# Graph network with edge gathers on one core: a second tile fetched row by row in the two convolution passes, partly by ScalarE, from byte addresses

**Profile.** One profiled execution on the slowest core, in us unless ns is written; L12 is line 12 of the kernel. 1 busy time (PEld: TensorE's weight loads), 2 busy tenths in 40 slices (PEclk: granted clock), 3 DMA queues, 4 the chain that ended last, 5 costly groups with the idle time before them and its releaser, 6 DMA issues. The chain is left out here.

```text
span 12093.8 us, 203118 instructions
## 1 busy us (share of the span) xinstructions
PE 9511.2 (79%) x34164; PEld 6794.4 (56%) x34164; DVE 7489.2 (62%) x15604; ACT 4880.9 (40%) x11020; POOL 9065.8 (75%) x9632
## 2 busy tenths in 40 slices
PE   6877777777777888899999999977777777777777
PEld 4555555555555555566666666655555555555555
DVE  5544444444444555566666666667777777777777
ACT  3333333333333344444444444444444444444444
POOL 7777777777777777777777777767777777777776
PEclk9999999999999655555555555555555555555555
DMA  3222222222222222222222222222222222222222
GB/s 99 47 48 48 48 50 48 49 49 48 50 48 48 67 52 51 52 57 55 57 56 56 57 56 57 56 53 53 52 54 54 53 54 53 53 54 53 54 53 56
DMA packets 615602, 652.08 MB, mean 54 GB/s; under 512 B 446920, under 2 KB 447401, under 8 KB 613946
## 3 DMA queue, kind: packets, MB, share of 16 engines
q0 software_dynamic: 306528, 471.44, 18.7%
q1 hardware_dynamic: 256342, 144.36, 5.1%
q10 hardware_dynamic: 51712, 27.54, 0.8%
HBM read 604.73 MB, written 39.43 MB: 53 GB/s over the span
## 5 line engine op out<-in xcount | busy, mean ns | idle before, releaser
L1350 PE MATMUL ps_pre<-w_e,conv_hid 97*128 97x96 f32 x12896 | 3271.2, 433 | 1133.2 <-DVE conv_part L639 1119.9
L1350 PEld LDWEIGHTS ps_pre<-w_e,conv_hid 97*128 97x128 f32 x12896 | 2877.1, 327 | 1878.1 <-issue 1270.2
L1350 PE MATMUL ps_pre<-last_w_q,last_hid 128*128 128x96 f32 x6448 | 1628.5, 432 | 1103.6 <-issue 489.3
L1350 PEld LDWEIGHTS ps_pre<-last_w_q,last_hid 128*128 128x128 f32 x6448 | 1439.9, 327 | 1489.3 <-issue 731.0
L621 ACT ACTIVATE conv_part<-ps_pre 128x384 bf16<-128x384 f32 x1736 | 815.8, 470 | 3498.6 <-DVE ps_pre L680 3494.9
L279 POOL DMA_INDIRECT early_got<-p_rows,early_idx x1612 | 1522.7, 945 | 513.9 <-issue 452.9
L645 PE MATMUL ps_win<-conv_part,conv_hot 128*112 128x288 bf16 x6448 | 1906.1, 446 | 1.5 <-DVE conv_part L639 1.4
L279 POOL DMA_INDIRECT early_got<-h_rows,early_idx x1612 | 1521.8, 944 | 511.3 <-issue 470.2
L279 POOL DMA_INDIRECT early_got<-in_x_rows,early_idx x1612 | 1524.2, 946 | 495.9 <-issue 445.7
L279 POOL DMA_INDIRECT last_got<-p_rows,early_idx x1581 | 1493.0, 944 | 481.9 <-issue 421.0
L279 POOL DMA_INDIRECT conv_got<-h_rows,early_idx x1581 | 1491.8, 944 | 481.9 <-issue 437.4
(11 more groups left out here) (255 smaller groups left out, 10734.6 us busy)
## 6 DMA issues: line engine op xcount, KB each, us to landing
conv_got<-in_x_rows SPq DMA_DIRECT2D x3968, 0.4 KB
conv_got<-h_rows SPq DMA_DIRECT2D x3968, 0.4 KB
last_got<-p_rows SPq DMA_DIRECT2D x3968, 0.4 KB
conv_row<-ea_parts SPq DMA_DIRECT2D x372, 84.5 KB
last_row<-ea_parts SPq DMA_DIRECT2D x372, 84.5 KB
early_got<-in_x_rows,early_idx POOLq DMA_INDIRECT x1612, 2.5
early_got<-h_rows,early_idx POOLq DMA_INDIRECT x1612, 2.5
early_got<-p_rows,early_idx POOLq DMA_INDIRECT x1612, 2.5
```

The lines of the kernel that those rows point to most:

```text
L1350: mm = pe.matmul(ps["pre"][q % 2][:, t * C:(t + 1) * C], hid[q % 2][0:P if last else C1, t * P:(t + 1) * P], w_q[j % U][:, c * C:(c + 1) * ...
```

**Timings so far.**

| | before |
|---|---|
| median of 3 runs | 12096.75 us (12095.92 to 12102.89) |
| the profiled execution | 12095.76 us, span 12093.8 us |
| TensorE busy | 9511.2 us, 79% |
| GpSimd busy | 9065.8 us, 75% |
| VectorE busy | 7489.2 us, 62% |
| ScalarE busy | 4880.9 us, 40% |
| DMA, mean rate | 54 GB/s over the span |

**Computes.**

```python
def _gine_conv(x, src, dst, e, W1, b1, W2, b2):
    msg = jax.nn.relu(x[src] + e)
    agg = jax.ops.segment_sum(msg, dst, num_segments=x.shape[0])
    h = x + agg
    h = jax.nn.relu(h @ W1 + b1)
    h = jax.nn.relu(h @ W2 + b2)
    return h

# first layer
e = jax.nn.relu(edge_attr @ W_l0 + b_l0) @ W_l1 + b_l1
h = jax.nn.relu(_gine_conv(x, src, dst, e, W00, b00, W01, b01))
h = jax.nn.relu(_gine_conv(h, src, dst, e, W10, b10, W11, b11))
x = _layernorm(x + h, axis=-1)

# second layer
node_feat = _mlp(x, W_node, b_node, g_node, beta_node)
edge_feat = _mlp(edge_attr, W_edge, b_edge, g_edge, beta_edge)
message = jnp.concatenate([x[row], x[col], edge_feat], axis=1)
message = _mlp(message, W_msg, b_msg, g_msg, beta_msg)
agg = jax.ops.segment_sum(message, col, num_segments=node_feat.shape[0])
x = _layernorm(x + agg + node_feat, axis=-1)
```

**Modification.** In conv0 and conv1 a second tile, tile 25 of slab 2, leaves GpSimd. SyncE fetches 80 of its rows, and ScalarE the other 48, three at the end of each of sixteen chunks, with addresses loaded twelve at a time. The first hand-fetched tile moves to place 25 of slab 3, in all passes. The addresses of these rows, for all iterations, are multiplied by the row's 384 bytes once at the start and kept in HBM; the row DMAs then use byte views of the table and of the buffer. SyncE loads up to 16 addresses at a time and not 8. The last pass keeps one hand-fetched tile.

```diff
-BATCH = 8
-HAND = [(V - 1, 15, ((1, 0, 48), (2, 48, 88), (3, 88, 128)))]
-HAND_OF = {"conv0": 1, "conv1": 1, "last": 1}
+BATCH = 16
+HAND = [(V - 1, T - 1, ((1, 0, 32), (2, 32, 80), (3, 80, P))), (V - 2, T - 1, ((0, 0, 48), (1, 48, 80)))]
+HAND_OF = {"conv0": 2, "conv1": 2, "last": 1}
+ROW_BYTES = {"conv0": 384, "conv1": 384, "last": 384}
+ACT_TILE, ACT_FROM, ACT_ROWS, ACT_CHUNKS, ACT_LOADS = 1, 80, 3, range(1, 17), 12
+SPARE = 2
...
+            def load_hand_nodes(self, sp):
+                for n, (slab, t, _) in zip(self.hand_n, HAND):
+                    src = a["src_t"].rearrange("(k v) p t -> k v p t", v=V)[:, slab, :, t:t + 1]
+                    sp.dma_start(n[:].rearrange("k (p i) -> k p i", i=1), src, allow_slow_non_contiguous=True).then_inc(early["handin"], 16)
+
+            def hand_places(self, v, sem):
+                v.wait_ge(early["handin"], 16 * len(HAND))
+                for n in self.hand_n:
+                    v.tensor_scalar(n[:], n[:], float(4 * C), None, ALU.mult).then_inc(sem, 1)
...
                 def load_hand(sp, h, k):
-                    slab, t, _ = HAND[h]
-                    sp.dma_start(hand_i[h][:].rearrange("o (p i) -> o p i", i=1),
-                                 a["src_t"][bass.ds(k * V + slab, 1), :, t:t + 1],
-                                 allow_slow_non_contiguous=True).then_inc(s[f"hand_idx{h}"], 16)
+                    sp.dma_start(hand_i[h][:], hand_at[h:h + 1, bass.ds(k * P, P)]).then_inc(s[f"hand_idx{h}"], 16)
+
+                def store_hand_places(sp):
+                    sp.wait_ge(s["hand_made"], len(HAND))
+                    for h, n in enumerate(prep.hand_n):
+                        sp.dma_start(hand_at[h:h + 1, :].rearrange("o (k p) -> (o k) p", p=P), n[:]).then_inc(s["hand_kept"], 16)
+                    for x in (h1_all, p_all):
+                        sp.dma_start(x[NPAD:NPAD + 1, :], ones[0:1, 0:C]).then_inc(s["hand_kept"], 16)
+                    sp.wait_ge(s["hand_kept"], 16 * (len(HAND) + 2))
...
+                        to = got[slab][:].bitcast(U8)
                         for at in range(lo, hi, BATCH):
-                            _, nodes = nc.values_load_multi_w_load_instructions(
-                                hand_i[h][0:1, at:at + BATCH], engines=(mybir.EngineType.SP,), min_val=0, max_val=NPAD - 1,
+                            end = min(at + BATCH, hi)
+                            _, places = nc.values_load_multi_w_load_instructions(
+                                hand_i[h][0:1, at:end], engines=(mybir.EngineType.SP,), min_val=0, max_val=4 * C * (NPAD - 1),
...
-                            for p, node in zip(range(at, at + BATCH), nodes):
-                                sp.dma_start(got[slab][p:p + 1, t * C:(t + 1) * C], table[bass.ds(node, 1), :]).then_inc(s[f"hand{h}"], 16)
+                            for p, place in zip(range(at, end), places):
+                                sp.dma_start(to[p:p + 1, 4 * t * C:4 * t * C + ROW_B],
+                                             bytes_of[bass.ds(place, ROW_B)].unsqueeze(0)).then_inc(s[f"hand{h}"], 16)
...
+                def act_rows(act, k, q):
+
+                    if HANDS <= ACT_TILE:
+                        return
+                    slab, t, _ = HAND[ACT_TILE]
+                    if q == 0:
+                        load_act_places(act, k)
+                    if q not in ACT_CHUNKS:
+                        return
+                    n = (q - ACT_CHUNKS[0]) * ACT_ROWS
+                    at = ACT_FROM + n
+                    if n == 0:
+                        act.wait_ge(s["act_idx"], 16 * (k + 1))
+                        act.nop(nofuse=True)
+                        if not opening(k):
+                            act.wait_ge(s["add"], Q * (k - 1) + NC_ * slab + t // CH + 1)
+                            act.nop(nofuse=True)
+                    if n % ACT_LOADS == 0:
+                        _, places_act[0] = nc.values_load_multi_w_load_instructions(
+                            hand_act[0:1, at:at + ACT_LOADS], engines=(mybir.EngineType.Activation,), min_val=0, max_val=4 * C * (NPAD - 1),
+                            skip_runtime_bounds_check_because="src names rows of the table, and the padding its last one")
+                    to = got[slab][:].bitcast(U8)
+                    for p in range(at, at + ACT_ROWS):
+                        place = places_act[0][(p - ACT_FROM) % ACT_LOADS]
+                        act.dma_start(to[p:p + 1, 4 * t * C:4 * t * C + ROW_B],
+                                      bytes_of[bass.ds(place, ROW_B)].unsqueeze(0)).then_inc(s[f"hand{ACT_TILE}"], 16)
...
                     plan += [(2, lambda k, q: second_part(act, q, q % 2, Q * k + q)), (1, message)]
                     if last:
                         plan += [(1, lambda k, q: square_message(act, q, q % 2, Q * k + q, left(k, q)))]
+                    plan += [(0, lambda k, q: act_rows(act, k, q))]
```

More of the change, by code:

```diff
@@ L21 @@
 I32 = mybir.dt.int32
+U8 = mybir.dt.uint8
 ALU = mybir.AluOpType
@@ L219, in gnn_kernel @@
         fits = sb("fits", [1, 1], I32)
+        hand_act = sb("hand_act", [1, P], I32)
         hand_i = [sb(f"hand_i{h}", [1, P], I32) for h in range(len(HAND))]
@@ L250, in gnn_kernel @@
         slab_sum = sb("slab_sum", [C, S])
-        h1_rows = nc.dram_tensor("h1_rows", (NPAD, C), F32, kind="Internal").ap()
-        p_rows = nc.dram_tensor("p_rows", (NPAD, C), F32, kind="Internal").ap()
+        h1_all = nc.dram_tensor("h1_rows", (NPAD + 1, C), F32, kind="Internal").ap()
+        p_all = nc.dram_tensor("p_rows", (NPAD + 1, C), F32, kind="Internal").ap()
+        h1_rows, p_rows = h1_all[0:NPAD, :], p_all[0:NPAD, :]
+        hand_at = nc.dram_tensor("hand_at", (len(HAND), ITERS * P), I32, kind="Internal").ap()
         q_rows = nc.dram_tensor("q_rows", (NPAD, C), F32, kind="Internal").ap()
@@ L264, in gnn_kernel @@
         early = {n: nc.alloc_semaphore(f"early_{n}") for j in range(EARLY) for n in (f"got{j}{g}" for g in range(len(GROUPS)))}
+        early["handin"] = nc.alloc_semaphore("early_handin")
         early |= {n: nc.alloc_semaphore(f"early_{n}") for n in ("const", "cols", "nearout", *(f"idx{j}" for j in range(V)))}
@@ L320, in __init__ @@
                 self.near_b = sb("near_b", [S, T * P], BF16, where)
+                self.hand_n = [sb(f"hand_n{h}", [ITERS, P], I32, where) for h in range(len(HAND))]
             def gathers(self, gp, s):
@@ L433, in edge_pass @@
             HANDS = HAND_OF[name]
+            wide_table = p_all if last else h1_all if stats else table
+            bytes_of = wide_table.rearrange("n c -> (n c)").bitcast(U8)
+            ROW_B = ROW_BYTES[name]
             with ExitStack() as st:
@@ L449, in edge_pass @@
                 idx = early_idx
-                got = early_got + [sb(f"{name}_got{j}", [P, T * C], F32, st) for j in range(EARLY, V)]
+                got = early_got + [sb(f"{name}_got{j}", [P, T * C + SPARE], F32, st) for j in range(EARLY, V)]
                 AT = 64 if stats else 0
@@ L568, in fetch_rows @@
                                 skip_runtime_bounds_check_because="src names rows of the table, and the padding its last one")
-                            for p, node in zip(range(at, at + BATCH), nodes):
-                                sp.dma_start(got[slab][p:p + 1, t * C:(t + 1) * C], table[bass.ds(node, 1), :]).then_inc(s[f"hand{h}"], 16)
-                        if hi == P and not final:
+                            for p, place in zip(range(at, end), places):
+                                sp.dma_start(to[p:p + 1, 4 * t * C:4 * t * C + ROW_B],
+                                             bytes_of[bass.ds(place, ROW_B)].unsqueeze(0)).then_inc(s[f"hand{h}"], 16)
@@ L572, in fetch_rows, with load_act_places @@
+                        if hi == (ACT_FROM if h == ACT_TILE else P) and not final:
                             load_hand(sp, h, k + 1)
+                def load_act_places(act, k):
+                    if split_edges and opening(k):
+                        act.wait_ge(s["hand_kept"], 16 * (len(HAND) + 2))
+                    act.dma_start(hand_act[:, ACT_FROM:P], hand_at[ACT_TILE:ACT_TILE + 1, bass.ds(k * P + ACT_FROM, P - ACT_FROM)]
+                                  ).then_inc(s["act_idx"], 16)
@@ new lines, in edge_pass @@
+                places_act = [None]
+                def act_rows(act, k, q):
[23 more added lines that the diff above has]
+                                      bytes_of[bass.ds(place, ROW_B)].unsqueeze(0)).then_inc(s[f"hand{ACT_TILE}"], 16)
@@ L741, in prepare @@
                         v.wait_ge(s["cols"], 16)
+                        prep.hand_places(v, s["hand_made"])
                     v.drain().then_inc(s["init"], 1)
@@ L1234, in sync_windows @@
                             load_idx(sp, j, j)
-                    for h in range(HANDS):
-                        load_hand(sp, h, 0)
+                        for h in range(HANDS):
```

(6 more changed lines are left out.)

**Outcome.** New time over old: 1.0041, so close to no change.

| | before | after |
|---|---|---|
| median | 12099.05 us (8 runs, 12094.70 to 12104.26) | 12149.23 us (8 runs, 12144.47 to 12152.18) |
| ratio | | 1.0041, 95% interval 1.0030 to 1.0052 |
| span of the profiled execution | 12093.8 us | 12142.6 us |

The change made the kernel 50 us slower. The 62 gathers are gone from GpSimd, and in conv1 they pay: from GpSimd's first gather of the pass to its last it was 3985.9 us before and 3948.5 us after, 37.4 us less, where 31 gathers of 1.248 us are 38.7. In conv0 the same distance grew from 3990.7 to 4075.1 us. The last pass is as before, within 2 us.

What follows compares the result with a forecast made beforehand. GpSimd's gathers were taken to bound all three passes. 12096.75 us, minus 77.5 for 62 gathers, plus 5 for conv1, gave 12024 us, range 12010 to 12080; faster by over 0.2% had 0.81, within 0.2% 0.10, slower 0.09.

Steps and rivals of the forecast that it cites:

- The change takes 62 gathers of 1.25 us off the path that sets the end: GpSimd, conv0 and conv1: one gather fewer in each of 62 iterations, 77.5 us off; the last pass keeps its 103.
- Making the addresses at the start adds a few DMAs while GpSimd is gathering ahead, and is charged nothing: Start of the kernel: making the addresses adds a few DMAs while GpSimd still gathers ahead; charged nothing.
- ScalarE gets 48 rows, 24 us, beside 57.8 us busy in 130: room in the sum, and in conv0 also in the order: ScalarE, each conv iteration: 48 rows cost 24 us beside 57.8 busy in 130; they fit, with conv1 tighter than conv0.
- On SyncE 208 rows at 0.50 us fit, and a row should be cheaper: SyncE, each conv iteration: 208 rows take 105 of 127.5 us; larger loads and no multiplication should make a row cheaper.
- In conv1 up to 7 of ScalarE's 24 us an iteration could show, and 5 us in all are charged: conv1: VectorE waits for ScalarE's features behind rows; 17 us slack, up to 7 us an iteration could show, 5 charged.
- The loss named as the strongest way to a slower time: conv1: loop from addition through ScalarE's rows binds, 131 not 127.5 us an iteration, 108 us lost, about 12130; slower 0.09.

**Why the prediction was wrong.**

Forecast were 12024 us and faster; the kernel went from 12099.05 to 12149.23 us, by a ratio of 1.0041 (1.0030 to 1.0052).

**The main cause is two costs on engines that were held to be free: a start that is 70 us later in GpSimd's stream, and a jump back in ScalarE's loop that grew from 0.2 to 2.7 us and holds GpSimd up in 21 iterations of conv0.** The two stalls are 70 and 50 us, and the 62 gathers give 77.

*The change takes 62 gathers of 1.25 us off the path that sets the end.* Right where GpSimd stayed the limit. In conv1 an iteration fell from 128.62 to 127.40 us, and the pass by 37.4 us.

*Making the addresses at the start adds a few DMAs while GpSimd is gathering ahead, and is charged nothing.* This is the larger failure. Each of the two loads that fetch the numbers takes 3,968 single elements of four bytes. They held SyncE's queue for 28 us and the load behind them for 23 us, and VectorE, which multiplies the numbers, waited 50 us for them. SyncE's loads of the indices for iteration 1 stand behind all that and behind 112 row DMAs instead of 48; GpSimd needed them at 134 us and had them at 208, a stall of 74 us. At iteration 3 it was still 70 us late (462.5 against 392.7 us). With the same bytes loaded in long runs the stall was 28 us and the time 12103.5 us, so 46 us are the price of the short elements. With the indices of the first two slabs also ahead of the row DMAs the stall before iteration 1 was gone, so the other 28 us were the 112 row DMAs, but the time fell only by some 8 us more. GpSimd then stood 12.5 us for the indices of the third slab, still behind row DMAs, and 12.1 us at iteration 3 for TensorE, which had itself waited for edge rows behind them. The trace had shown that there was no room: the index load was issued 5 us before GpSimd used it. The Trainium skill (DMA: Bandwidth & Descriptors, Rules for kernel authors) says that a DMA whose last dimension isn't contiguous becomes one descriptor per element, and advises to rearrange. The traces agree: the two loads of 3,968 elements make 7,936 more packets than the same bytes in long runs, and took 28 us to issue against 0.9.

*ScalarE gets 48 rows, 24 us, beside 57.8 us busy in 130: room in the sum, and in conv0 also in the order.* Here the time of the instructions was counted and not their number. A row cost ScalarE little (a DMA instruction is 0.23 us at the median). But the loop's body grew from 197 to 303 instructions in the later iterations of conv0, and the jump back to its start then took 2.7 us. In conv0 the body begins with a copy for which VectorE waits, and TensorE behind it waits on VectorE, so GpSimd stood 2.4 us, 21 times, 50 us in all. With half the rows on ScalarE (253 instructions) the jump was 0.23 us and an iteration 127.35 us instead of 129.74. The kernel before, with 112 idle waits in that loop and no other change, got the same 2.7 us jump, 129.73 us an iteration and 22 us more time. The rows' own time is not it: in iterations 4 to 9 of the changed kernel all 48 rows are on ScalarE too, but the jump took 0.2 us or less, and an iteration took 127.3 to 127.4 us. An iteration with the long jump is as long with 103 gathers as with 102: while the jump is there, the loop of the other engines limits conv0, and taking a gather away gains nothing. Counted against the kernel before, the later iterations of conv0 lost 1.15 us each.

A long jump costs nothing by itself: in conv1 of the kernel before, ScalarE's loop jumped back in 2.74 us and VectorE's in 2.78 us in the same 21 iterations, and an iteration took 128.62 us, its 103 gathers; what counts is who waits for the first instructions of the body. Length isn't all of it either. With the waits added to conv0 alone, the untouched conv1 loop of 281 ScalarE instructions jumped in 0.19 us and not 2.74, so where a loop comes to lie in the engine's program also decides, and no run separates the two for the body of 303.

The Trainium skill (Runtime: NRT & Kernel Launch, Instruction fetch mechanics) states that a taken branch whose target isn't in the window of the two pages held must wait for a fetch, and a page there is 256 instructions.
*On SyncE 208 rows at 0.50 us fit, and a row should be cheaper.* Right for the sum: 0.386 us from row to row, 208 rows in each iteration of 127.4 us in conv1 with no stall. Wrong for the order at the start, where the row DMAs stand ahead of the index load (28 of the 74 us) and of the edge rows: from 160 to 413 us TensorE waited 15.6 us for edge rows, where the kernel before had no such wait, and 30.7 us with 232 rows on SyncE.

*In conv1 up to 7 of ScalarE's 24 us an iteration could show, and 5 us in all are charged.* VectorE's wait for ScalarE's features did grow, from 448.0 us to 679.2 us in 3,300, but it went into the slack: the waits for the gathers fell from 438 to 261 us (207.4 + 53.5), and GpSimd had no stall. The loss named as the strongest way to a slower time was in the wrong pass and of the wrong kind; that its 12130 us is near the measured time is chance.

With both faults lessened (long runs, 24 rows) the kernel takes 12084.18 us, 0.9987 of the kernel before (0.9977 to 0.9997). The remaining 60 us to the forecast are, by GpSimd's gaps in that trace, 30 us before iteration 1, 23 us at iteration 3 and 10 us in conv1. No version with the right rows and a cheap start was tried.

**What to carry to other kernels.**

Work moved to an idle engine has to be priced in three ways: its time, what stands behind it in that engine's order, and the length of the loop that it makes. The last can't be told from a count alone, since the same body jumped in 0.2 or in 2.7 us; look in the trace for the gap between the last instruction of a loop's body and the first of the next round, and for what the other engines take from that first instruction. Before a load is added at the start, see how much earlier than its use the next load of that queue is issued; where it is 5 us, even a small DMA is on the path, and one of thousands of four-byte elements isn't small.

**What the runs showed of the hardware.**

- A jump back in a loop took ScalarE at most 0.25 us for bodies of up to 260 instructions and 2.4 to 3.0 us for bodies of 303 to 389. Bodies of 281 to 287 took either time, even in one and the same loop: conv1's in the kernel before took 2.5 to 2.9 us, and 0.19 us once waits had been added to conv0's.
- VectorE's jumps took 0.2 to 0.3 us with 297 instructions and fewer and 2.7 to 3.1 us with 360 to 362. In the last pass the jump took 3.4 to 3.7 us before with 383 instructions, and 0.24 us after with 382, so length alone doesn't decide; the last pass took the same time to 2 us.
- Two DMAs of 3,968 four-byte elements each moved them in one packet per element and cost 28 us of issue on SyncE, nearly all on the second; an ordinary load issued after them took 23 us to issue instead of 0.58. In long runs the two took 0.93 us.
- Address registers are cheaper in larger loads: 8 of them took SyncE 0.78 us and 16 took 1.23 us at the median. With the multiplication gone too, a row fell from 0.51 to 0.386 us, while the DMA instruction itself stayed at 0.23 us.
